# Norms of the coming context and of the gate, moved from VectorE to GpSimd

## The diff under test

The norms of the context of batches 1 to 3, and both norms of the gate of batches 0 to 2, are issued by GpSimd right behind the roots. VectorE keeps those of the context of batch 0 and of the gate of the last batch. A new semaphore holds the next batch's moments back until the second norm has read the old ones, and GpSimd waits for it before the scatter.

```diff
+        def centred(out, src, mean, root):
+            return pool.tensor_scalar(out, src, mean, root, ALU.subtract, ALU.mult)
+
+        def context_norm(b):
+            pool.wait_ge(ctx_root_done, b + 1)
+            for t in range(ST):
+                centred(ctx_in[:, t, :], ctx_in[:, t, :], ctx_mean_var[:, t, 0:1], ctx_root[:, t:t + 1]).then_inc(ctx_normed, 1)
+
+        def gate_norm(b):
+            pool.wait_ge(g_root_done, b + 1)
+            for t in range(NT):
+                centred(xn[:, t, :], x1[:, b * NT + t, :], g_mean_var[:, t, 0:1], g_root[:, t:t + 1]).then_inc(g_normed, 1)
+
+        def twice_norm(b):
+            for t in range(NT):
+                centred(xf[:, b * NT + t, 0:D], x1[:, b * NT + t, :], g_mean_var[:, t, 0:1], g_twice[:, t:t + 1]).then_inc(g_twice_done, 1)
+            pool.wait_ge(g_twice_done, (b + 1) * NT)
...
             if b > 0:
                 gate_root(b - 1)
+                gate_norm(b - 1)
             if b < LAST:
                 context_root(b + 1)
+                context_norm(b + 1)
+            if b > 0:
+                twice_norm(b - 1)
             if b > 0:
                 for i in range(2 * NT):
                     scatter(b - 1, i // 2, i % 2)
...
         def gate_moment(b):
             dve.wait_ge(g_stats_done, (b + 1) * NT)
+            if b > 0:
+                dve.wait_ge(g_twice_done, b * NT)
...
-            if m == 3:
-                ctx_norm(b + 1, j)
...
-            if m == 2 and 2 <= j < 6:
-                gate_norm(b - 1, j - 2)
-            if m == 4 and j < 4:
-                twice_norm(b - 1, j)
```

More of the change, by code:

```diff
@@ L434, in program_parts @@
     at_ready, at_hi, at_lo, y_ready, y_added = sem("at_ready"), sem("at_hi"), sem("at_lo"), sem("y_ready"), sem("y_added")
-    g_stats_done, g_moments, g_root_done, g_normed = sem("g_stats_done"), sem("g_moments"), sem("g_root_done"), sem("g_normed")
+    g_stats_done, g_moments, g_root_done, g_normed, g_twice_done = (
+        sem("g_stats_done"), sem("g_moments"), sem("g_root_done"), sem("g_normed"), sem("g_twice_done"))
     g_turned, g_copied, logits_ready, logits_done = (
```

## What the kernel has to compute

```python
x = x + xattn(layernorm(x), ctx)         # x: 4 x 512 x 256, ctx: 4 x 1024 x 256
x = x + ffn(layernorm(x))

def xattn(latents, context):             # 16 heads of 64
    lat, ctx = layernorm(latents) * w + b, layernorm(context) * w + b
    q, (k, v) = lat @ Wq, split(ctx @ Wkv)
    attn = softmax(clip(q @ k.T * 64 ** -0.5, -11, 11))
    return (attn @ v) @ Wo + bo

def ffn(x):                              # 8 experts, 2 per token
    top_vals, top_idx = top_k(x @ Wg, 2)
    comb = onehot(top_idx) * softmax(top_vals) * alpha
    return sum(comb[e] * (gelu((layernorm(x) * w[e] + b[e]) @ fc1[e] + b1[e]) @ fc2[e] + b2[e]) for e in experts)
```

## Baseline

| | before |
|---|---|
| median of three runs (lowest to highest) | 1017.95 us (1016.04 to 1019.2) |
| time of the profiled execution | 1015.14 us |
| its span in the profile | 1013.4 us |
| TensorE (matmul) busy | 924.7 us, 91% |
| VectorE busy | 903.0 us, 89% |
| ScalarE busy | 807.7 us, 80% |
| GpSimd busy | 164.5 us, 16% |
| chain that ended last | VectorE 50%, TensorE 26%, ScalarE 10% |

### Its profile

How to read it: one execution, slowest core, us unless ns; L and a number is a source line. 1 busy time by engine, 2 the same in 40 slices (tenths; PEclk the granted TensorE clock), 3 DMA queues, 4 the chain that set the end, 5 groups by cost and what they waited for, 6 DMA issues and landing times.

```text
span 1013.4 us, 32781 instructions
## 1 busy us (share of the span) xinstructions
PE 924.7 (91%) x13118; PEld 653.1 (64%) x13118; DVE 903.0 (89%) x1666; ACT 807.7 (80%) x1279; POOL 164.5 (16%) x163
## 2 busy tenths in 40 slices
PE   3889999999899999989999999999768988999995
PEld 2456567677566766756676676667556756777773
DVE  6999999999999999999999999999979999666663
ACT  5888889888888898888889888978677877566662
POOL 3020000002200003230000402003004252223322
PEclk9999999999999999999999999999999999999998
DMA  8700000170000018000001500001384463322221
GB/s 276 200 2 2 2 3 2 40 198 23 3 1 2 2 50 231 23 1 2 2 2 51 168 24 2 2 2 45 126 306 114 122 192 89 48 46 50 46 43 22
DMA packets 51458, 64.96 MB, mean 64 GB/s; under 512 B 3392, under 2 KB 47312, under 8 KB 51184
## 3 DMA queue, kind: packets, MB, share of 16 engines
q1 hardware_dynamic: 43648, 53.07, 17.1%
q0 software_dynamic: 7232, 9.60, 5.5%
q10 hardware_dynamic: 432, 0.19, 0.1%
HBM read 33.80 MB, written 29.05 MB: 62 GB/s over the span
## 4 chain that ended last, share of the span: by engine, by line
DVE 50%; PE 26%; ACT 10%; issue 7%; DMA 4%; SPq 1%; POOL 1%; DVEq 0%; POOLq 0%; ACTq 0%
DVE space L911 18%; DVE space L906 8%; DVE w L846 7%; ACT space L734 4%; PE ps L306 4%; PE ps L1372 3%; PE ps L1330 3%; DMA out<-xf 3%; PE ps L1435 2%; PE ps L298 2%; ACT space L727 2%; PE ps L300 2%; PE ps L299 2%; PE ps L308 2%; DVE space L919 2%
## 5 line engine op out<-in xcount | busy, mean ns | idle before, releaser
L734 ACT ACTIVATE space<-space 128x1024 f16<-128x1024 f32 x256 | 267.8, 1055 | 77.5 <-DVE space L906 77.0
L911 DVE SCALAR_TENSOR_TENSOR space<-space 128x1024 f16<-128x1024 f16 x256 | 311.7, 1220 | 12.6 <-ACT space L734 11.8
L727 ACT ACTIVATE space<-ps 128x1024 f32<-128x1024 f32 x256 | 247.5, 1023 | 11.7 <-PE ps L1372 11.4
L1389 PE MATMUL ps<-w,space 128*128 128x65 f16 x2048 | 212.0, 194 | 29.7 <-DVE space L911 22.4
L1389 PEld LDWEIGHTS ps<-w,space 128*128 128x128 f16 x2048 | 187.9, 98 | 59.7 <-issue 30.7
L1391 PE MATMUL ps<-w,space 128*128 128x64 f16 x2048 | 211.7, 192 | 0.0
L1393 PE MATMUL ps<-spare,space 128*128 128x65 f16 x2048 | 211.5, 194 | 0.0
L1391 PEld LDWEIGHTS ps<-w,space 128*128 128x128 f16 x2048 | 187.0, 98 | 9.4 <-issue 0.3
L1372 PE MATMUL ps<-w 64*128 64x512 f16 x1536 | 188.6, 379 | 0.0
L1393 PEld LDWEIGHTS ps<-spare,space 128*128 128x128 f16 x2048 | 187.2, 97 | 0.0
L906 DVE TENSOR_SCALAR space<-space 128x1024 f32<-128x1024 f32 x256 | 166.2, 688 | 3.7 <-ACT space L727 2.8
(11 more groups left out here) (214 smaller groups left out, 1475.7 us busy)
## 6 DMA issues: line engine op xcount, KB each, us to landing
rows_by_expert<-blank SPq DMA_DIRECT2D x32, 530.0 KB, 11.5
w_even<-in_L_ffn_fc_w SPq DMA_DIRECT2D x12, 512.0 KB, 4.8
w_odd<-in_L_ffn_fc_w SPq DMA_DIRECT2D x12, 512.0 KB, 6.7
xf<-rows_by_expert SPq DMA_DIRECT2D x39, 132.5 KB
w_even<-in_ctx SPq DMA_DIRECT2D x4, 1024.0 KB, 6.2
space<-in_L_ffn_fc_w SPq DMA_DIRECT2D x8, 512.0 KB, 8.2
x<-in_x SPq DMA_DIRECT2D x4, 512.0 KB, 6.9
space<-in_L_xattn_Wkv SPq DMA_DIRECT2D x2, 1024.0 KB, 13.8
```

The costliest lines, as they stand in the source:

```text
L727: act.activation(expo[:, u % E_RING], ps[:, bank:bank + 2, :].rearrange("p a b -> p (a b)"), ACT.Exp, scale=DH ** -0.5, bias=math.log(LO_S ...
L734: act.activation(p_hi[:, u % P_RING], expo[:, u % E_RING], ACT.Copy, scale=1 / LO_SCALE).then_inc(hi_done, 1)
L911: dve.scalar_tensor_tensor(out=p_lo[:, u % P_RING], in0=p_hi[:, u % P_RING], scalar=-LO_SCALE, in1=expo[:, u % E_RING], op0=ALU.mult, op1= ...
L1389: pe.matmul(o_ps(h, n, OW), p_hi[:, slot, w], vals[:, parity, st, h, 0:OW], start=st == 0 and n == 0, stop=False, skip_group_check=True)
```

## Timing with the edit

New time over old: 0.9905, so faster.

| | before | after |
|---|---|---|
| median of four runs (lowest to highest) | 1017.29 us (1016.04 to 1019.2) | 1008.02 us (1007.39 to 1010.16) |
| ratio, 95% interval | | 0.9905 (0.989 to 0.992) |
| span in the profile | 1013.4 us | 1006.3 us |
| VectorE busy | 903.0 us | 892.5 us |
| GpSimd busy | 164.5 us | 265.2 us |

What follows compares the result with a forecast made beforehand. VectorE was taken to bind only in a batch's middle heads, with TensorE's slack limiting the gain. 17.8 us saved less 12 us price left 6 us on VectorE, some 4 reaching the end: 1014 us, range 1008 to 1022.

Steps and rivals of the forecast that it cites:

- who sets the pace: In the attention, VectorE sets the pace only in a batch's middle heads; TensorE has some 2 us of slack in 22.
- the size of the ceiling: Gain in the attention heads limited by TensorE's slack: with no price on the other side, up to about 12 us.
- the price on VectorE: GpSimd's norms hold VectorE up during SBUF-only softmax operations: about 0.25 us per norm, 12 us in 48.
- the same two thirds: Share of VectorE's net saving in the attention that shortens the kernel: some 4 of 6 us.
- the strongest counter-case: Norms on GpSimd take about 1 us, hold VectorE 0.6: 29 us replace 17.8, about 1026 us; chance of slower 0.20.
- lateness costs nothing: Norms finishing late on GpSimd cost nothing themselves, since their consumers have tens of microseconds of time.

Runs made afterwards that it cites:

- second measurement: The changed kernel run once more with no edit, beside the kernel before (1017.45 us): 1008.75 us, ratio 0.9915.

## Afterwards

### Why the kernel became faster by twice what was forecast

**Main cause.** VectorE set the pace in the heads that carry the norms (a head is here one step m, a pair of heads), and the change takes 48 operations, 17.8 us by their busy time, out of its queue, while the same work on GpSimd costs VectorE a fraction of that. The price was the wrong term. With the norms cut to one column each, so that GpSimd hardly touched SBUF, 30 heads of attention took 11.7 us less than before; with the whole norms they took 8.0 us less. The price on the path is the difference, 3.7 us. Left on VectorE and added on GpSimd as well, the 48 norms made the same heads 3.8 us longer and the kernel 4.1 us slower (1021.53 against 1017.45 us). Both ways it is 0.08 us per norm.

**Right: who sets the pace. By luck: the size of the ceiling.** The prediction said that VectorE binds in three heads of a batch, that TensorE has some 2 us of slack there, and that without any price up to about 12 us could be gained. The kernel with one column per norm gave 11.7 us. That this falls short of the 17.8 us taken away is seen in the heads: at m = 4 TensorE was busy all 21.00 us of the head, and VectorE 19.79. But the forecast's own terms, 5 us in each of two batches and half of that in each of two more, add up to 15 us and not to 12. Measured were 3.4 us in a batch with norms of both kinds and 2.6 us in a batch with one; the heads did not have 2 us each to give (in batch 1 they gave 1.1, 1.6 and 0.6 us).

**Wrong: the price on VectorE.** The prediction put 0.25 us of VectorE's time on each norm, 12 us in 48, and was left with 6 us on VectorE, of which 4 were to reach the end. In the trace after, VectorE's operations grew by 4.3 us in all: the clip from 163.6 to 165.3 us, the copy of the values from 17.9 to 19.6 us, the split from 8.3 to 8.7 us and its casts from 3.8 to 4.3 us. Where one of them grew it was by 0.07 to 0.23 us, most often by about 0.19 us; in the attention 31 operations were so much longer than the median of their kind, against 3 before. With 4.3 us in place of 12, and the same two thirds reaching the end, the forecast's sum gives 9 us.

The false step was to take the length of GpSimd's instruction for the time in which it holds VectorE up. The length was itself estimated at 0.5 us and was 1.24 us at the least, 2.1 us on average; by that reasoning the forecast should have become worse, and the strongest counter-case (1 us each, 0.6 us of it held, 1026 us) had a length nearer the truth. But much of the length is GpSimd waiting, some 42 of 101.6 us if 1.24 us is a norm without it; a norm over one column took between 0.36 and 2.5 us. And even while a norm was running, from 278.29 to 279.54 us, the remainder's operation of 1.21 us, which reads two SBUF tiles, started at 278.97 us and was no longer than ever. This reads as if GpSimd mostly yields and VectorE waits only where GpSimd gets in between two of its operations. No run isolates that: the norm may have made its last access before 278.97 us.

The Trainium skill says in "SBUF — State Buffer", section "Who interferes with whom", that VectorE's 2-port operations contend with GpSimd, as do those with two SBUF inputs when GpSimd reads SBUF, and that whoever issues first holds the shared pair for the whole instruction while the other fully blocks. VectorE's side of it agrees with the trace (a norm stretched to 2.91 us across a remainder and two clips). GpSimd's side does not show here: its norms of 1.24 us and more made an operation of VectorE at most 0.23 us longer. The Trainium skill's "Perfetto Trace Analysis", section "GPSIMD Engine Instruction", warns that GpSimd's spans are unreliable as durations and advises timing by the spacing of starts. In this trace the spacing agrees with the spans (eight norms in 16.5 us, 2.06 us each); neither tells what the norms cost VectorE.

**Right: lateness costs nothing.** The norms take 101.6 us on GpSimd, but no wait of the attention's other engines ends at them.

**Partly open.** The medians differ by 9.3 us (8.7 us in the second measurement), the 30 heads by 8.0 and 8.2. The rest lies outside of them: the first head ended at 59.8 us in the profile before and at 59.7, 61.0 and 62.1 us in those of the changed kernel, its repetition and the kernel with one column; the last head took from 28.6 to 29.6 us. The profiled execution of the kernel before, at 1015.14 us, was also 2.2 us below its median. Nothing ties these to the change, and the intervals of the ratios are wider than the difference. Which accesses of GpSimd cause the 0.19 us was not isolated.

### What to carry to other kernels

When an engine that binds hands small operations to an idle one that may hold it up, price them by what the binding engine's own operations grow by, not by how long the helper's instructions look: here five to six times the duration on GpSimd cost VectorE less than a quarter of what it was freed of. A kernel that adds the helper's work without taking any away, and one that takes the work away without adding it, give price and ceiling apart from each other. Then look in which stretches another engine is full already (TensorE at m = 4 here), since the gain stops there.

### What was not expected of the hardware

- A norm of 128 x 256 in float32 takes VectorE 0.41 us and GpSimd 1.24 us at best, 2.1 us on average beside a VectorE that is 96% busy; over one column it is 0.36 us at best.
- The delay is lopsided: in 48 norms GpSimd made VectorE's operations 4.3 us longer in all, and by estimate had some 42 us of delay itself (101.6 us less 48 times 1.24 us).
- Of VectorE's operations the clip, the scaled copy and the split with its cast grew; the rounding's remainder, with two inputs in SBUF and the longest of those in the heads, kept its 309.3 us (with the norms on both engines 309.8 us).
